# Conditioned two-layer attention on one core: high halves of q and k copied from ScalarE's queue, epsilon on GpSimd, x normalised two slots later, x loaded behind k's copies

**Profile.** The page is one execution under the profiler, slowest core; times in us unless marked ns, Lnnn a source line. Parts: engine busy times, 40 slices in busy tenths (PEclk is TensorE's granted clock), DMA queues, the critical chain, the costliest instruction groups (busy, mean ns, idle before and its releaser), DMA issues. The chain is left out here.

```text
span 3022.6 us, 43763 instructions
## 1 busy us (share of the span) xinstructions
PE 2785.9 (92%) x13890; PEld 1948.9 (64%) x13890; DVE 1914.1 (63%) x3292; ACT 1223.7 (40%) x2040; POOL 1338.6 (44%) x582
## 2 busy tenths in 40 slices
PE   6998899899889989988998968999999999999997
PEld 3555555555455555555555536888888888888886
DVE  5665665665566566556656546677777777677674
ACT  2444444444444444444444442333333333333332
POOL 0354545555554555555455532333333333333332
PEclk8999999999999999999999979999999999999999
DMA  7445545444554544455454440111111111111110
GB/s 214 93 68 89 88 70 86 77 82 74 88 88 69 87 78 82 75 88 88 69 87 64 69 140 32 47 46 46 46 46 46 46 46 46 46 46 46 46 31 28
DMA packets 114915, 211.44 MB, mean 70 GB/s; under 512 B 12408, under 2 KB 14508, under 8 KB 114876
## 3 DMA queue, kind: packets, MB, share of 16 engines
q1 hardware_dynamic: 114876, 210.94, 35.2%
HBM read 74.87 MB, written 34.18 MB: 36 GB/s over the span
## 5 line engine op out<-in xcount | busy, mean ns | idle before, releaser
L862 DVE TENSOR_REDUCE negmax<-max_bank 128x1 f32<-128x512 f32 x1024 | 682.2, 688 | 519.8 <-PE max_bank L497 519.6
L728 ACT ACTIVATE probs<-exp_bank 128x512 f32<-128x512 f32 x1024 | 598.7, 595 | 707.4 <-PE exp_bank L512 700.5
L271 POOL TENSOR_TENSOR probs_sum<-probs_sum,probs 128x2048 f32<-128x2048 f32 x126 | 577.2, 4581 | 224.7 <-ACT probs L728 222.8
L497 PE MATMUL max_bank<-k_stack,q_stack 98*128 98x512 f32 x1024 | 459.8, 453 | 127.0 <-DMA k_stack<-k_stage 87.5
L271 POOL TENSOR_TENSOR probs_sum<-probs 128x2048 f32<-128x2048 f32 x63 | 288.8, 4584 | 639.8 <-PE sums_bank L537 549.0
L497 PEld LDWEIGHTS max_bank<-k_stack,q_stack 98*128 98x128 f32 x1024 | 198.8, 196 | 426.7 <-issue 240.8
L512 PE MATMUL exp_bank<-q_stack,k_stack 100*128 100x512 f32 x1024 | 421.5, 423 | 23.7 <-ACT probs L728 23.5
L523 PE MATMUL y_bank<-probs,v_sb 128*32 128x512 f32 x2048 | 289.2, 638 | 0.7 <-ACT probs L728 0.7
L512 PEld LDWEIGHTS exp_bank<-q_stack,k_stack 100*128 100x128 f32 x1024 | 196.6, 195 | 109.2 <-ACT probs L728 71.8
L1489 POOL TENSOR_TENSOR sT_lo<-silu,sT_hi 128x512 fp32r<-128x512 f32 x128 | 172.9, 1371 | 176.0 <-DVE sT_hi L1604 176.0
L1270 PE MATMUL b_work<-ident,area 128*128 128x128 f32 x1536 | 192.8, 280 | 23.2 <-DVE area L1573 11.6
(11 more groups left out here) (203 smaller groups left out, 5326.4 us busy)
## 6 DMA issues: line engine op xcount, KB each, us to landing
q_stack<-q_stage SPq DMA_DIRECT2D x192, 256.0 KB
k_stack<-k_stage SPq DMA_DIRECT2D x192, 256.0 KB
x_sb<-in_x SPq DMA_DIRECT2D x16, 1024.0 KB, 5.3
yT_scratch<-y_stage SPq DMA_DIRECT2D x64, 256.0 KB
area<-yT_scratch SPq DMA_DIRECT2D x16, 1024.0 KB, 5.2
area<-in_x SPq DMA_DIRECT2D x64, 256.0 KB, 2.7
out_x<-result SPq DMA_DIRECT2D x64, 256.0 KB, 2.0
mask_bias<-mask_bias_scratch SPq DMA_DIRECT2D x16, 256.0 KB, 3.3
```

The costliest lines, as they stand in the source:

```text
L271: eng.tensor_tensor(probs_sum[:, :, :], so_far, probs[:, mt, :, :], ALU.add).then_inc(probs_added, 1)
L497: pe.matmul(max_bank[m % 2][:, :], q_stack[0:ROWS_MAX, g, j, nt * P:(nt + 1) * P], k_stack[0:ROWS_MAX, g, j, :], start=True, stop=True).th ...
L728: act.activation(probs[:, mt, j, :], exp_bank[k % 2][:, :], ACT.Exp).then_inc(exp_done, 1)
L862: dve.tensor_reduce(negmax[:, m:m + 1], max_bank[m % 2][:, :], AXX, ALU.max, negate=True).then_inc(max_done, 1)
```

**Old kernel.**

| | before |
|---|---|
| median of 3 runs | 3028.05 us (3022.44 to 3029.22) |
| the profiled execution | 3024.44 us, span 3022.6 us |
| TensorE busy | 2785.9 us (92%) |
| VectorE busy | 1914.1 us (63%) |
| ScalarE busy | 1223.7 us (40%) |
| GpSimd busy | 1338.6 us (44%) |
| granted clock of TensorE, mean | 0.958 |
| DMA queue q1 | 210.94 MB, 35.2% of 16 engines |

**Task.**

```python
def _L0_cond_ref(x, emb, src_mask, norm_w, norm_b, q_w, q_b, k_w, k_b, v_w, v_b, ...):
    xn = layer_norm(x, norm_w, norm_b)                      # eps = 1e-5
    q = (xn @ q_w + q_b).reshape(Bx, Tx, H, -1)             # H = 16 heads of 32
    k = (xn @ k_w + k_b).reshape(Bx, Tx, H, -1)
    att = jnp.einsum('bnhl,bmhl->bnmh', q, k)
    att = att + (1.0 - mask) * -1000000.0
    att = jax.nn.softmax(att, axis=2)
    v = ((xn @ v_w + v_b) * src_mask[:, :, None]).reshape(Bx, Tx, H, -1)
    y = jnp.einsum('bnmh,bmhl->bnhl', att, v).reshape(Bx, Tx, Dx)
    ...                                                     # film, silu, out_w
    return x + h
```

**Patch.** Three things move. The two copies of q's high part and the two of k's are issued from ScalarE's queue, behind a wait for its own high part; SyncE's queue keeps the low part, behind VectorE. Epsilon is added to the variance by GpSimd, right before its power, and no longer by VectorE, and x is normalised in slots 5 to 8 of g=1, no longer 3 to 6. The load of x for batch b+2 is issued in g=2 behind the copies of k and ahead of the shift rows, no longer ahead of the copies of q.

```diff
--- before.py
+++ after.py
@@ -188,7 +188,7 @@
         bias_made, bias_full, v_bias_done = sem("bias_made"), sem("bias_full"), sem("v_bias_done")
         bias_turned, bias_done = sem("bias_turned"), sem("bias_done")
         mb_step, mb_stored = sem("mb_step"), sem("mb_stored")
-        x_in, ln_stats = sem("x_in"), sem("ln_stats")
+        x_in, ln_stats, var_done = sem("x_in"), sem("ln_stats"), sem("var_done")
         rstd_done, xhat_done = sem("rstd_done"), sem("xhat_done")
         work_full, work_read = sem("work_full"), sem("work_read")
         hi_done = sem("hi_done")
@@ -253,7 +253,20 @@
         def step_of(b, g):
             return b * NG + g
 
+        HIGHS = 2 * NG + TT
+
+        def high_count(b, g, i):
+
+            return TT + 4 + HIGHS * b + (2 * g + (TT if g > 1 else 0)) + i + 1
+
         STACK_DMAS = 2 * 3 + 1
+        HIGH_ROWS = {"q": (0, 2), "k": (0, 1)}
+        LOW_ROW = {"q": 1, "k": 2}
+
+        def stack_rows(n, row, g):
+            dst = {"q": q_stack, "k": k_stack}[n]
+            return dst[DH0 * row:DH0 * row + DH0, g, :, :].bitcast(F32)
+
         order = {n: dict(src=by_head, dst=as_by_head) if n in "qk" else {} for n in "qkv"}
 
         def add_probs(eng, s, mt, first=False):
@@ -310,13 +323,8 @@
                 sp.dma_start(k_stack[96:98, g, :, :].bitcast(F32),
                              mb_dram[b].unsqueeze(1).broadcast_to([2, HG, T])).then_inc(stack_in[g], DMA)
 
-            def stack(n, g):
-                parts = {"q": (0, 1, 0), "k": (0, 0, 1)}[n]
-                dst = {"q": q_stack, "k": k_stack}[n]
-                for row, part in enumerate(parts):
-
-                    sp.dma_start(dst[DH0 * row:DH0 * row + DH0, g, :, :].bitcast(F32),
-                                 stage[n][:, part, :].bitcast(F32)).then_inc(stack_in[g], DMA)
+            def stack_low(n, g):
+                sp.dma_start(stack_rows(n, LOW_ROW[n], g), stage[n][:, 1, :].bitcast(F32)).then_inc(stack_in[g], DMA)
 
             def shift_rows(b, g, count):
 
@@ -346,7 +354,7 @@
             for g in range(2):
                 for i, n in enumerate("qk"):
                     sp.wait_ge(work_read, TT + 2 * g + i + 1)
-                    stack(n, g)
+                    stack_low(n, g)
 
             sp.wait_ge(film_full, 1)
             sp.wait_ge(w_split, 3)
@@ -362,22 +370,21 @@
 
                         sp.wait_ge(exp_full, SLOTS * (step_of(b, g) - 1))
                     mask_rows(s_b, s_g)
-                if g == 2 and not last:
-
-                    sp.wait_ge(work_full, use(b, 1, f"x{TT - 1}")[1] + 1)
-                    if not (type(b) is int and b + 2 >= B):
-                        load_x(b + 2)
                 if not last or g < NG - 2:
                     sp.wait_ge(work_read, use(b, g, "q", last)[1] + 1)
-                    stack("q", s_g)
+                    stack_low("q", s_g)
 
                 if not (first and g == 0):
                     store_y(b, g - 1) if g else store_y(b - 1, NG - 1)
                 if not last or g < NG - 2:
                     sp.wait_ge(work_read, use(b, g, "k", last)[1] + 1)
-                    stack("k", s_g)
+                    stack_low("k", s_g)
                 if g == 0 and not first:
                     store_sums(b - 1)
+                if g == 2 and not last and not (type(b) is int and b + 2 >= B):
+
+                    sp.wait_ge(work_full, use(b, 1, f"x{TT - 1}")[1] + 1)
+                    load_x(b + 2)
                 if not last or g < NG - 1:
                     n_b, n_g = (b, g + 1) if g + 1 < NG else (b + 1, 0)
                     shift_rows(n_b, n_g, use(b, g, "m", last)[1] + 1)
@@ -425,9 +432,11 @@
 
             def inverse_deviation(b):
 
-                pool.wait_ge(ln_stats, 3 * (b + 1))
+                pool.wait_ge(ln_stats, 2 * (b + 1))
+                pool.tensor_tensor(var_eps[:, :], mv[:, :, 1], var_eps[:, :], ALU.add).then_inc(var_done, 1)
                 if not (type(b) is int and b == 0):
                     pool.wait_ge(xhat_done, TT * b)
+                pool.wait_ge(var_done, b + 1)
                 pool.tensor_tensor(rstd[:, :], var_eps[:, :], minus_half[:, :], ALU.pow).then_inc(rstd_done, 1)
 
             def step(b, g, first=False, last=False):
@@ -708,6 +717,12 @@
                 act.activation(stage[what][:, 0, :], work_bank[count % 2][:, :], ACT.Identity,
                                bias=bias[what][:, g:g + 1]).then_inc(hi_done, 1)
 
+            def stack_high(what, g, highs):
+
+                act.wait_ge(hi_done, highs)
+                for row in HIGH_ROWS[what]:
+                    act.dma_start(stack_rows(what, row, g), stage[what][:, 0, :].bitcast(F32)).then_inc(stack_in[g], DMA)
+
             def mask_value(b, mt, number):
 
                 act.wait_ge(work_read, number + 1)
@@ -765,6 +780,7 @@
                         act.wait_ge(stack_in[0], DMA * STACK_DMAS)
                     high_of(what, g, n, n)
                     n += 1
+                    stack_high(what, g, n)
             copy_film(0)
             high_of_w("v")
             act.wait_ge(cols_done, 2)
@@ -790,6 +806,7 @@
                             act.wait_ge(stack_in[p_g], DMA * STACK_DMAS * (p_b + 1))
                             static, number = use(b, g, what, last)
                             high_of(what, (g + 2) % NG, number, static)
+                            stack_high(what, (g + 2) % NG, high_count(b, g, "qk".index(what)))
                     if g == 1 and not last and k in X_TURNS:
                         tt = X_TURNS.index(k)
                         static, number = use(b, 1, f"x{tt}")
@@ -822,13 +839,11 @@
                     last = dve.bn_stats(stats[:, tt, :], x_sb[:, tt, :])
                 last.then_inc(ln_stats, 1)
 
-                dve.wait_ge(ln_stats, 3 * b + 1)
+                dve.wait_ge(ln_stats, 2 * b + 1)
                 dve.memset(var_eps[:, :], EPS)
                 for tt in range(TT):
                     last = dve.bn_aggr(mv[:, tt, :], stats[:, tt, :])
                 last.then_inc(ln_stats, 1)
-                dve.wait_ge(ln_stats, 3 * b + 2)
-                dve.tensor_tensor(var_eps[:, :], mv[:, :, 1], var_eps[:, :], ALU.add).then_inc(ln_stats, 1)
 
             def normalise_x(b, tiles):
 
@@ -985,12 +1000,6 @@
                     dve.tensor_tensor(film_a[i][:, :, :], film_a[i][:, :, :], by_row(shared.n2w[i]), ALU.mult)
                     dve.tensor_tensor(film_b[i][:, :, :], film_b[i][:, :, :], film_c[:, i, :, :], ALU.add)
 
-            HIGHS = 2 * NG + TT
-
-            def high_count(b, g, i):
-
-                return TT + 4 + HIGHS * b + (2 * g + (TT if g > 1 else 0)) + i + 1
-
             def step(b, g, last=False):
                 has_next = not last or g < NG - 1
                 n_b, n_g = (b, g + 1) if g + 1 < NG else (b + 1, 0)
@@ -1001,8 +1010,8 @@
                     for i, what in enumerate("qk"):
                         if k == QUARTERS[what][-1] + 1 and (not last or g < NG - 2):
                             low_of(what, (g + 2) % NG, use(b, g, what, last)[0], high_count(b, g, i))
-                    if g == 1 and not last and 3 <= k < 3 + TT:
-                        normalise_x(b + 1, [k - 3])
+                    if g == 1 and not last and 5 <= k < 5 + TT:
+                        normalise_x(b + 1, [k - 5])
                     if g == 1 and not last and k - 1 in X_TURNS:
                         tt = X_TURNS.index(k - 1)
                         low_of_x(tt, use(b, 1, f"x{tt}")[0], high_count(b, 1, 2 + tt))
```

**Forecast.** The prediction took TensorE to bound the attention stage, where the change acts. 15 x (3.5 + 1.5 - 0.5) = 68 us, less 19, leaves 49, plus perhaps 15, gave 2964 us, 8 times in 10 between 2920 and 3005.

**Outcome.** Run time went down by 3.6%.

| | before | after |
|---|---|---|
| median | 3027.56 us (3022.44 to 3029.22) | 2915.64 us (2913.73 to 2919.41) |
| ratio | | 0.9635, 95% interval 0.9618 to 0.9651 |
| the profiled execution | 3024.44 us, span 3022.6 | 2913.82 us, span 2912.0 |
| VectorE busy | 1914.1 us | 1823.8 us |

The code of the projection stage is the same; the gain is in the attention stage, about 6.9 us for each batch.

A forecast was written before the change was run, and what follows sets the result against it.

The forecast's parts named there:

- 6.1 us a batch in which VectorE was held: Around g=1: epsilon addition on GpSimd removes 4.0 us of held VectorE, normalising two slots later removes 2.1.
- g=1 could give 4.8 us at most, and would give 3.5: In g=1, TensorE idles 4.8 us because of VectorE; of 6.1 us removed, 3.5 reach TensorE.
- the sum: Whole kernel: 15 x (3.5 + 1.5 - 0.5) = 68 us, less 19, leaves 49; 15 more may be added.
- 15 us in all for the clock and a part of the idle in g=2: Added to the 49 us: a part of g=2's idle and a higher granted clock may add 15 us.
- the copies of g=2 would start 1.5 us sooner: In g=2, copies into k_stack start 1.5 us sooner; the continuous chain carries that to its end.
- 0.5 for the load of x: The later load of x lies ahead of the small shift rows on the same queue; 0.5 us taken off.
- ScalarE's issuing would cost 0.3 us a step, 19 us in all: ScalarE issues four copies a step, perhaps 0.3 us felt per step; 64 x 0.3 = 19 us.
- the strongest way to the other side: ScalarE held 2.5 us a step, 1.3 reaching TensorE, 83 us in all, copies no sooner: 3058 us; no chance given.

**Why the direction was right and the size wrong.**

**The main cause.** Step g=1 of each batch was bound by two things at once, and the change removed both. VectorE was held behind GpSimd's long additions (4.02 us for the epsilon addition, 2.67 us for the first normalisation), and the copies of q and k into their stacks, a chain that took 16.4 to 17.1 us from q's first copy to the first maxima of the next step wherever a wait for it ended a step g=1 or g=2, in every kernel run, began 12.5 us into the step and ended it with a wait of 1.1 us. After the change that first copy goes out 6.8 us in, as soon as ScalarE has q's high half, and neither of VectorE's two instructions is held: the addition, on GpSimd, takes 0.20 us and the normalisation 0.54. g=1 went from 29.0 to 22.9 us, and it alone is 6.1 of the 6.9 us a batch. With VectorE's part alone (epsilon on GpSimd, x normalised two slots later) the kernel was 27.6 us faster and g=1, now 25.1 us, ended in a wait of 2.0 us for copies; with the copies' part alone (high halves from ScalarE's queue, x loaded later) it was 56.9 us faster and g=1, at 26.7 us, still waited for VectorE; with both it was 111.9 us faster.

**That VectorE was held, and would not be: right.** The prediction read 6.1 us a batch in which VectorE was held, and they are gone from the trace: VectorE's busy time fell from 1914.1 to 1823.8 us, that is by 90 us, or 15 times 6.0. The Trainium skill, page "SBUF — State Buffer", section "Who interferes with whom", says that a VectorE instruction with two SBUF inputs, or one in a two-port mode, and a GpSimd instruction that reads SBUF exclude each other for the whole of whichever began first. By that rule, the trace agrees: the epsilon addition ended at 644.48 and GpSimd's addition at 644.45, while two of VectorE's maxima, which read PSUM, kept their 0.69 us beside GpSimd's next addition.

**That g=1 could give 4.8 us at most, and would give 3.5: wrong, and this is the step that failed.** It gave 6.1. The bound was read as TensorE's idle time, 28.90 us less 24.14 busy, and all of that idle was put down to VectorE, though 1.1 us of it was the wait for copies at the step's end. But busy time is not work: the window of the kernel before behind VectorE's holds shows TensorE busy without a gap at half its clock,

```profile
655.30:658.70 3.40, 3.40 (x9) 2.59 (x8) 2.44 (x5) 0.60 (x1) 0.00 (x0) 0.51 1.09 155
```

and after the change g=1 runs at a granted clock of 1.00 (0.94 before) with 21.61 us busy for the same matmuls. So 3.4 us came from idle and 2.5 from busy time, which over 15 batches is 38 us, where the sum had 15 us in all for the clock and a part of the idle in g=2. The 3.4 us at half clock explain about 1.7 of the 2.5 (an estimate, half of 3.4); the rest stays open. The Trainium skill, page "TensorE: Matmul & The Clock Gate", section "What's actually happening", says that the clock is gated by how busy the engine has lately been; the trace agrees, as the stretch at 1.2 GHz shown here follows waits of 0.43 and 0.97 us for VectorE's maxima, and those around g=2's end begin in a wait.

**That the gains of the two parts could be added: wrong.** The sum took 3.5 us for VectorE and 1.5 for the copies as independent terms, the first in g=1, the second in g=2. With VectorE freed and the copies left, g=1 ran into the chain of copies, waited 2.0 us for it, and g=2 then took 27.3 us, at the lower clock for most of its first 6.8, where it had taken 25.0: only 1.2 of 3.9 us stayed in the batch. Moving epsilon alone even made the kernel 0.27% slower, and the two parts together gave 27 us more than their sum of 84.5. The early copies were worth 2.3 us in g=1 too, which the sum did not have.

**That the copies of g=2 would start 1.5 us sooner and the end with them, less 0.5 for the load of x: nearly right in size, not in its reason.** g=2 fell by 1.35 us, from 25.0 to 23.7. The prediction called the chain of copies continuous from q's first copy on. It is not: between q's copies and k's the DMA share falls to 0.28 for 0.8 us (0.25 after the change), and k's copies, too, were issued 1.6 us sooner, which is a second reason for the end to come sooner. How much either did is not shown, as no run moved q's copies without k's. Against k's as the only cause stands that in step g=1, without the early copies, k's were issued 5.7 to 7.2 us behind q's (one batch of each of four kernels), and the chain from q's first copy still took 17.1 to 16.4 us. What the load costs had another cause than the one named: not the shift rows behind it, for which no wait was seen, but the copies of k beside it, and a longer g=3 after. With the load put back to the start of g=2 the kernel took 2902.17 us, 13 us less.

**That ScalarE's issuing would cost 0.3 us a step, 19 us in all: wrong.** Two copies hold its queue for 1.21 us, but g=0, a step that TensorE fills, stayed at 24.8 us (24.9 before). Nor did the strongest way to the other side come about, in which that issuing cost 83 us: with the same early copies issued by SyncE the kernel took 2922.52 us, no less than with ScalarE's queue. The Trainium skill, page "DMA: Bandwidth & Descriptors", section "Rules for kernel authors", says that spreading copies over issuing engines saves issue time and adds no bandwidth, since all run on the same 16 engines. By that rule, the trace agrees: the chain of g=2 took 16.95 us from two queues and 17.08 from one.

The terms as forecast were 4.5 us a batch less 19 us in all plus 15 for the clock and the idle in g=2; as measured they are 6.1 in g=1, 1.35 in g=2 and 0.5 lost in g=3, and no cost of issuing. The 0.5 us lost in g=3 go with the place of the lower clock. In both kernels the lower clock lasted about 6.8 us around the end of the wait in g=2, but in the batch shown it began 2.5 us ahead of that end before (1.3 to 2.9 in twelve batches) and only 1.0 us ahead after the change (0.7 to 1.1), and so more of it fell on matmuls:

```profile
692.91:699.73 6.82, 4.32 (x14) 1.73 (x14) 0.69 (x1) 0.60 (x1) 3.05 (x1) 0.50 0.05 7
```

```profile
653.93:660.75 6.82, 5.80 (x17) 2.92 (x18) 1.37 (x2) 0.60 (x1) 3.37 (x1) 0.50 0.32 109
```

The first window is of the kernel before, whose wait ended at 695.41, the second of the kernel after, whose wait ended at 654.95. The terms add up to 104 of the 112 us; the rest lies outside the 15 steps of each kind, partly in a stretch behind them that differed by up to 10 us between executions of all kernels.

**What to carry to other kernels.**

Where a step ends in a wait for copies, time the chain from its first issue, and look for gaps in it: it ends sooner when each part is sent as soon as it is made, here on one queue as well as on two. Before a hold is priced by the idle time around it, look for the limit right behind it, since a freed engine may only reach the next wait, and look at the granted clock, since busy time at half clock is also there to be won. Two changes that free two limits of the same step have to be tried together; either alone may show little or even lose.

**What the runs showed of the hardware.**

A short wait costs TensorE twice. Behind the 2.4 us wait at the end of g=2 the kernel after ran at 1.2 GHz for most of the next 6.8 us:

```profile
654.95:661.75 6.80, 6.80 (x21) 3.73 (x22) 1.74 (x3) 0.72 (x2) 2.35 (x1) 0.57 0.18 65
```

The step after it, g=3, took 27.5 us at a granted clock of 0.89, where g=0, with as many matmuls (121 and 122 in the windows) and no wait ahead of it, takes 24.8 at 1.00:

```profile
654.95:682.47 27.52, 27.52 (x121) 16.89 (x122) 13.16 (x21) 11.23 (x19) 13.12 (x4) 0.89 0.49 84
682.47:707.28 24.81, 24.81 (x122) 15.60 (x121) 16.51 (x31) 12.62 (x22) 13.81 (x4) 1.00 0.50 76
```

So a wait of 2.4 us cost some 5 us of each batch, an estimate from 2.4 and the 2.7 us between the two steps. The price is not fixed: with the load of x put back, behind waits of 1.8 to 2.1 us, g=3 took 26.3 to 26.6 us in eight of twelve batches and 27.7 or 27.8 in the other four.

A load of 1 MB from HBM, issued beside copies within SBUF, slowed both: issued ahead of them it landed in 5.3 us (median), behind k's copies in 10.4 us, and with it out of their way the chain of copies in g=2 took 16.5 us, no longer 16.9 (means of twelve batches).
